# Expert results added straight into the output by scatters, one at a time

## The chip, the cores and the metric

The kernel runs on one core of a Trainium2 chip. The metric is the device time of one execution in microseconds (us), lower is better. The core has TensorE (PE; its weight loads are listed as PEld), VectorE (DVE), ScalarE (ACT), GpSimd (POOL) and SyncE (SP), which here only starts DMAs. Work that moves data between the chip's memory and the cores' own is done by 16 DMA engines.

## What is computed

A graph attention network of two layers over 6250 nodes with 256 features, and behind it a mixture of 8 experts of which each node takes two. What matters here is the second half:

```python
def _L0_ffn_ref(x, gate_w, gate_b, W1, b1, W2, b2):
    logits = xf @ gate_w + gate_b
    probs = jax.nn.softmax(logits, axis=-1)
    top2_vals, top2_idx = jax.lax.top_k(probs, 2)
    cw = zeros((N, Ee)).at[arange(N)[:, None], top2_idx].add(top2_vals)

    def step(acc, params):
        w1, bb1, w2, bb2, we = params
        h = jax.nn.gelu(xf @ w1 + bb1, approximate=False)
        y = h @ w2 + bb2
        return (acc + we[:, None] * y, None)
...
x = x + _L0_gnn_ref(_layernorm(x, axis=-1), edge_index, ...)
x = x + _L0_ffn_ref(_layernorm(x, axis=-1)[None], ...)[0]
```

The last line's left `x` is the FFN's incoming sum. Each row of the output is that sum plus two expert results, each times its share, which is a probability of the softmax.

## The kernel before

Nodes lie in 49 tiles of 128 rows (`NT`; the last has 106, `LAST`), in an order by number of edges, `kp.order`. The edge phase of the second layer finishes one tile after the other: VectorE writes the incoming sum into `mid`, SyncE stores it in the scratch tensor `kp.mid` (`store_mid`), and the normed row and the gate's logits stay in the core. Of the 49 tiles the first 20 (`DENSE`) pass through all experts within the edge phase, and their output is stored there (`out<-dense_total`). The other 29 (`TAIL`) are the case of this change.

`expert_phase` routes their 3690 rows. VectorE picks the two best experts of each row (`one`), ranks the rows of each expert with two products on TensorE, and so gets two slots of each row among 65 tiles of 128 slots (`SLOT_TILES`, `T`). ScalarE collects the rows in `fb.rows` (`move_y`), with the row's home address in one column more. GpSimd sends them with scatters into `kp.sent`: 29 times `send_first` and 29 times `send_second`, between which it rewrites the home column. `kp.sent` was filled with zeros before, so an empty slot has a home of 0, which is replaced by a spare row.

Then a loop over the 65 tiles of slots runs in software pipelining. Each engine has its steps written in a fixed order:

- SyncE: `load(k)`, the tile of slots from `kp.sent` into `xe`, of which there are two.
- TensorE, step k: `up(k+1)`, `turn_x(k+2)` (transposition of the input), `turn_h(k)` (transposition of the hidden tile), `down(k-1)`.
- VectorE, step k: `bias_h(k+1)`, `copy_h(k)`, `bias_y(k-1)` (result plus bias, into `ye`, of which there are two), `find_home(k+2)`.
- ScalarE, step k: `gelu(k)`, `copy_x(k+2)`.
- GpSimd, step k: `send(k+8)` (one second and one first send, until all 29 are out, which is 21 steps), `store(k)`: a scatter of the 128 result rows into the scratch tensor `kp.back`, at the homes in a ring of four columns.

`fb.pick`, the two shares of each row, are worked out by VectorE after the routing, with an exponential on ScalarE. The incoming sums come back from `kp.mid` in the loop (`load_mid`).

`combine_phase` is a block of its own behind the loop. For each of the 29 tiles SyncE loads the two results of each row from `kp.back`, ScalarE multiplies the second by its share, VectorE multiplies and adds the first and then adds the second, and ScalarE and GpSimd in turn store the tile in `out`.

Of the kernel before, what the change touches and what calls it, by code (L numbers as in the profile page):

```python
# [27 lines left out]
P = 128  # L28
N = 6250
# [113 lines left out]
def build(nc, x, src, dst, w1, a_src1, a_dst1, b1, w2, a_src2, a_dst2, b2,  # L143
          gate_w, gate_b, fw1, fb1, fw2, fb2, out):
    with ExitStack() as ctx:
# [14 lines left out]
        keep.spare = k("spare_home", [P, SLOT_TILES], F32)  # L160
# [16 lines left out]
        keep.sent = dram("sent", [STEPS * CLEAR, D + 1], F32)  # L177
        keep.back = dram("back", [(2 * TAIL + SLOT_TILES) * P, D], F32)
# [25 lines left out]
        with ExitStack() as ffn_ctx:  # L204
# [5 lines left out]
            fb.rows = fb.sb("tail_rows", [P, TAIL, D + 1], F32)  # L210
# [5 lines left out]
            expert_phase(nc, keep, fb, fw1, fw2, fb1, fb2)  # L216
            combine_phase(nc, keep, fb, out)
# [27 lines left out]
def start_phase(nc, kp, eb, x, src, dst, weights):  # L245
# [11 lines left out]
    with ExitStack() as ctx:  # L257
# [121 lines left out]
        with nc.Block(no_gpsimd_drain=True) as block:  # L379

            @block.gpsimd
            def _(pool):
# [33 lines left out]
                               allow_small_or_imprecise_dtypes=True).then_inc(const_done, 1)  # L416
                nc.gpsimd.iota(kp.home[:, :], [[2 * P, TAIL]], base=SLOT_TILES * P, channel_multiplier=2,
                               allow_small_or_imprecise_dtypes=True).then_inc(const_done, 1)
                nc.gpsimd.iota(kp.spare[:, :], [[P, SLOT_TILES]], base=0, channel_multiplier=1,
# [92 lines left out]
            def _(dve):  # L512
# [147 lines left out]
                def place_items():  # L660
# [3 lines left out]
                    nc.vector.tensor_copy(kp.order[:, :], kp.bank[5][0:1, 64:64 + NT])  # L664
                    in_halves = [kp.bank[5][0:PRO_SLOTS, 128 + 2 * o:130 + 2 * o] for o in range(2)]
# [92 lines left out]
            def _(pe):  # L758
# [64 lines left out]
                def place_items():  # L823
# [12 lines left out]
                    nc.tensor.matmul(kp.bank[5][0:1, 64:64 + NT], kp.ones[0:NT, 0:1], by_rank[:, :],  # L836
# [271 lines left out]
def edge_phase(nc, kp, eb, layer, heads, b1=None, x=None, b2=None, gate_w=None, gate_b=None, clear=None, ffn=None):  # L1108
# [19 lines left out]
    with ExitStack() as ctx:  # L1128
# [163 lines left out]
        zeros = b.sb(f"zeros_{layer}", [P, D + 1], F32)  # L1292
        zeros_ready = b.sem(f"zeros_ready_{layer}")
        sent_zeroed = b.sem(f"sent_zeroed_{layer}")
        with nc.Block(no_gpsimd_drain=True) as block:

            @block.sync
            def _(sp):
# [12 lines left out]
                def tile_at(k):  # L1311
                    return sp.value_load(kp.order[0:1, bass.ds(k, 1)], min_val=0, max_val=NT - 1)
# [26 lines left out]
                def dense(s, at):  # L1339
# [7 lines left out]
                    if number(s) and s == DENSE_AT + 1:  # L1347
                        sp.wait_ge(mid_out, 16 * GROUP)
                        for h in range(2):
                            load_total(0, h)  # L1350
# [37 lines left out]
                def store_mid(k):  # L1388
                    sp.wait_ge(mid_ready, k + 1)
                    sp.dma_start(kp.mid[bass.ds(k * P, P), :], mid[:, :]).then_inc(mid_out, 16)  # L1390
# [45 lines left out]
                else:  # L1436
# [5 lines left out]
                    sp.wait_ge(mid_out, 16 * NT)  # L1442
# [363 lines left out]
            def _(dve):  # L1806
# [118 lines left out]
                def begin_mid(k):  # L1925
                    dve.wait_ge(part_ready, k + 1)
                    dve.wait_ge(x_in, (k + 1) * 16)
                    if not number(k) or k >= 1:
                        dve.wait_ge(mid_out, k * 16)
# [216 lines left out]
def expert_phase(nc, kp, fb, fw1, fw2, fb1, fb2):  # L2146
# [6 lines left out]
    with ExitStack() as ctx:  # L2153
        b = kp.within(ctx)
        xe = b.sb("xe", [P, 2, D + 1], F32)
        home = b.sb("xe_home", [P, RING], I32)
        xet = b.sb("xet", [P, 2, D], F32)
# [12 lines left out]
        y_ready = b.sem("ye_ready")  # L2170
        home_ready = b.sem("home_ready")
        mid_in = b.sem("mid_back_in")
        y_out = [b.sem(f"ye_out{j}") for j in range(2)]
        top = b.sb("top", [P, TAIL], F32)
        prob = b.sb("prob", [P, TAIL, X], F32)
# [21 lines left out]
        homes_ready = b.sem("homes_ready")  # L2197
        y_moved = b.sem("tail_rows_moved")
# [21 lines left out]
        with nc.Block(no_gpsimd_drain=True) as block:  # L2220

            @block.sync
            def _(sp):
# [4 lines left out]
                def load(k, way, turn):  # L2228
                    j, after = way % 2, (way + 7) // 2
                    row = sp.value_load(fb.table_of[0:1, bass.ds(k + T, 1)], min_val=0, max_val=(T - 1) * P)  # L2230
                    if not early(k):
                        sp.wait_ge(x_turned, k - 1)
                        sp.wait_ge(home_ready, k - 1)
# [3 lines left out]

                def load_mid(t):
                    sp.dma_start(fb.rows[:, t, 0:D], kp.mid[bass.ds((t + DENSE) * P, P), :]).then_inc(mid_in, 16)

                def load_both(k, way, turn):
                    load(k, way, turn)
                    if way % 2 == 1:
                        load_mid(turn * 4 + way // 2)
# [5 lines left out]
                for k in range(8):  # L2250
                    load_both(k, k, 0)
# [394 lines left out]
```

## Time and profile before

| what | value |
|---|---|
| time, median of 3 runs | 4514.54 us (4512.98 to 4515.83) |
| profiled execution, span from first to last instruction | 4517.4 us |
| TensorE busy | 3511.2 us, 78% |
| VectorE busy | 2765.1 us, 61% |
| ScalarE busy | 2002.9 us, 44% |
| GpSimd busy | 3199.1 us, 71% |
| data moved | 678.71 MB, mean 150 GB/s |

The shares are means over stages with different limits. The edge phases take the time up to 4162 us, the routing and the expert loop that up to 4476 us, the combine phase the rest. The span stands for the profiled execution's own time; it lies 2.9 us (0.06%) above the median. In the rows, times are us from the span's start; a row of the timeline shows start, duration, engine, line, operation, output<-input and count, and in brackets the engine's idle time before it with what ended that. "issue" means that nothing in the profile was waited for.

### The profile page before, as it was taken

What the parts mean: (1) busy time and instruction counts of PE and PEld (TensorE: products, weight loads), DVE (VectorE), ACT (ScalarE), POOL (GpSimd) and SP (SyncE); (2) the same over time, 40 slices, a digit from 0 to 9 for tenths busy, and PEclk for the clock granted to TensorE, in tenths of its full rate; (3) what the DMA queues carried; (4) which work ended last, traced back from release to release, by engine and by line L of the source; (5) the groups of instructions that cost most, each with busy time, mean ns of one, the idle gap of its engine ahead of it and who ended that gap; (6) DMA issues with size and microseconds to landing.
All of it is one profiled execution on the core that took longest, in us unless ns stands there. A gap on an engine that the chain in (4) does not pass through costs nothing. (4 is left out here: it accounts for less than half of the span.)

```text
span 4517.4 us, 68106 instructions
## 1 busy us (share of the span) xinstructions
PE 3511.2 (78%) x14189; PEld 2444.3 (54%) x14190; DVE 2765.1 (61%) x8108; ACT 2002.9 (44%) x4381; POOL 3199.1 (71%) x3444
## 2 busy tenths in 40 slices
PE   7576676666676766666677998998998999995896
PEld 5354454544454544444455666665665666663564
DVE  6766666666666666665656555656655666565344
ACT  4333333333333333332335666666666666663222
POOL 5677777777777777775777777777777777774622
PEclk8677777777777777777677999999999999997898
DMA  5455555555555555553555565566555656655424
GB/s 153 135 137 139 140 141 139 137 141 139 139 141 139 136 140 140 139 139 98 141 147 155 168 174 171 174 173 173 174 171 171 174 168 179 174 160 186 138 84 143
DMA packets 332462, 678.71 MB, mean 150 GB/s; under 512 B 78379, under 2 KB 156045, under 8 KB 331932
## 3 DMA queue, kind: packets, MB, share of 16 engines
q0 software_dynamic: 162704, 446.85, 36.5%
q1 hardware_dynamic: 166903, 226.79, 16.9%
q10 hardware_dynamic: 2612, 2.36, 0.2%
q8 instruction: 89, 1.46, 0.1%
q14 instruction: 154, 1.25, 0.1%
HBM read 624.76 MB, written 58.95 MB: 151 GB/s over the span
## 5 line engine op out<-in xcount | busy, mean ns | idle before, releaser
L1463 POOL DMA_INDIRECT rows<-table,idx x3144 | 2972.1, 945 | 969.9 <-issue 911.7
L1693 PE MATMUL bank<-rows,hit 128*128 128x260 f32 (+1 forms) x6256 | 2037.1, 469 | 756.8 <-DVE acc L1893 725.4
L1693 PEld LDWEIGHTS bank<-rows,hit 128*128 128x128 f32 x6256 | 1367.6, 232 | 1281.1 <-DVE acc L1893 884.2
L1496 ACT ACTIVATE arg<-arg 128x32 f32<-128x32 f32 (+1 forms) x398 | 86.9, 218 | 1936.4 <-DVE arg L1850 1935.9
L1893 DVE TENSOR_TENSOR acc<-acc,bank 128x260 f32 (+1 forms) x1956 | 818.1, 418 | 100.1 <-PE bank L1693 22.1
L1843 DVE TENSOR_TENSOR arg<-rows,bank 128x32 f32<-128x32 f32 (+1 forms) x398 | 70.0, 176 | 906.4 <-DMA rows<-table,idx 904.2
L1858 DVE TENSOR_SCALAR hit<-bank,dst_at,edge_weight 128x128 f32<-128x128 f32 x1592 | 524.6, 402 | 21.2 <-ACT edge_weight L1502 21.0
L1863 DVE TENSOR_TENSOR rows<-rows,bank 128x1024 f32<-128x1024 f32 x398 | 466.1, 1211 | 2.0 <-ACT rows L1500 2.0
L1490 ACT ACTIVATE hit_t<-gap,ones 128x1024 bf16<-128x1024 bf16 x398 | 456.9, 1148 | 21.1
L1483 ACT ACTIVATE gap<-loc,minus_node 128x1024 bf16<-128x1024 bf16 x398 | 456.6, 1147 | 11.3 <-DMA loc<-loc_row 11.2
L1654 PEld LDWEIGHTS bank<-du,hit_t 128*128 128x128 bf16 x3136 | 250.4, 102 | 252.5 <-issue 167.8
L1654 PE MATMUL bank<-du,hit_t 128*128 x3136 | 319.3, 181 | 70.7 <-ACT hit_t L1490 62.0
L1748 PE MATMUL bank<-fw,fb 128*128 128x256 f32 x1280 | 333.1, 405 | 0.0
L1815 DVE TENSOR_TENSOR hit<-bank,dst_at 128x256 f32<-128x256 f32 x796 | 329.7, 415 | 0.0
L1732 PE MATMUL bank<-fw 128*128 (+1 forms) x640 | 316.4, 617 | 7.7 <-ACT fb L1559 7.2
L1748 PEld LDWEIGHTS bank<-fw,fb 128*128 128x128 f32 x1280 | 238.4, 196 | 81.4 <-issue 53.3
L1835 DVE TENSOR_REDUCE bank<-bank 128x64 f32<-128x192 f32 (+1 forms) x392 | 113.0, 288 | 270.6 <-PE bank L1693 258.9
L2290 POOL DMA_INDIRECT back<-ye,xe_home x65 | 62.5, 961 | 154.8 <-DVE xe_home L2415 131.1
L1732 PEld LDWEIGHTS bank<-fw 128*128 128x128 f32 x640 | 115.6, 193 | 99.5 <-issue 79.4
L2002 DVE SCALAR_TENSOR_TENSOR dense_total<-bank,dense_share_of_expert,dense_total 128x256 f32<-128x256 f32 x160 | 77.3, 483 | 137.7 <-PE bank L1748 136.4
L1559 ACT ACT_TABLE_LOAD x125 | 160.4, 1283 | 2.2
L1559 ACT ACTIVATE fb<-bank,dense_up_bias 128x512 f32<-128x512 f32 x160 | 109.5, 685 | 79.3 <-PE bank L1732 77.8
(373 smaller groups left out, 3030.9 us busy)
## 6 DMA issues: line engine op xcount, KB each, us to landing
loc<-loc_row SPq DMA_DIRECT2D x398, 256.0 KB, 3.5
rows<-table,idx POOLq DMA_INDIRECT x3144
fw<-in_L_ffn_W SPq DMA_DIRECT2D x96, 512.0 KB, 4.2
sent<-zeros SPq DMA_DIRECT2D x199, 42.2 KB
xe<-sent SPq DMA_DIRECT2D x65, 128.5 KB
got<-back SPq DMA_DIRECT2D x28, 256.0 KB, 5.5
table<-acc POOLq DMA_DIRECT2D x49, 130.0 KB
table<-acc SPq DMA_DIRECT2D x49, 128.5 KB, 2.4
```

Source lines behind the costliest of these rows:

```text
L1463: pool.indirect_dma_start(rows[:, way, n, 0:R], None, table, bass.IndirectOffsetOnAxis(idx[:, way, n:n + 1], 0)).then_inc(rows_in[way], 16)
L1483: nc.scalar.activation(gap[:, :], loc[:, way % 2, :], ACT.Abs, bias=kp.minus_node[:, 0:1]).then_inc(gap_ready, 1)
L1490: nc.scalar.activation(hit_t[:, way % 2, :, :].rearrange("p n e -> p (n e)"), gap[:, :], ACT.Relu, bias=kp.ones[:, 0:1], scale=-1.0).then_ ...
L1559: nc.scalar.activation(inner[:, c, :], dense_bank[:, 0:GROUP * P], ACT.Gelu, bias=up_b[:, e * CHUNKS + c:e * CHUNKS + c + 1]).then_inc(inn ...
L1654: last = nc.tensor.matmul(du_bank[:, n * 6 * H:(n + 1) * 6 * H], hit_t[:, way % 2, n, :], eb.du3[:, t, :, 0:2 * H], start=True, stop=True)
L1693: last = nc.tensor.matmul(sum_bank[(way + m) % 4][:, 0:R], hit[:, way, n, :], rows[:, way, n, 0:R], start=(n == UNITS[m][0]), stop=(n == U ...
L1732: last = nc.tensor.matmul(dense_bank[:, 0:GROUP * P], up_w[:, kc, c * P:(c + 1) * P], turned_y[:, kc, bass.ds(g * GROUP, GROUP), :].rearra ...
L1748: last = nc.tensor.matmul(dense_bank[:, 0:D], inner[:, c, i * P:(i + 1) * P], down_w[:, c, :], start=False, stop=(c == CHUNKS - 1))
L1815: nc.vector.tensor_tensor(hit[:, way, some, :], col.unsqueeze(1).to_broadcast([P, PAIR, P]), dst_at[:, way, some].unsqueeze(2).to_broadcas ...
L1858: last = nc.vector.tensor_scalar(hit[:, way, n, :], col, dst_at[:, way, n:n + 1], edge_weight[:, way % 2, n:n + 1], ALU.is_equal, ALU.mult)
L1863: nc.vector.tensor_tensor(r, r, weight[:, some, :].unsqueeze(3).to_broadcast([P, PIECE, H, D // H]), ALU.mult).then_inc(scaled, 1)
L1893: nc.vector.tensor_tensor(kp.acc[:, t, 0:R], kp.acc[:, t, 0:R], sum_bank[(way + m) % 4][:, 0:R], ALU.add).then_inc(added[m], 1)
```

## The change

The combine phase is gone. The edge phase stores each tile's incoming sum twice, in `kp.mid` and at its place in `out` (`store_mid` waits for both, so its counts double). A row is sent with two columns more instead of one: its home plus one, and its share; GpSimd rewrites the share between the two sends. The shares are worked out ahead of the ranks, from the logits' maxima: the first is the reciprocal of the sum of exponentials, the second the exponential of the difference times the first. In the loop VectorE finds the home with two instructions (an empty slot gets a row of the first tile, with a share of 0), ScalarE copies the share column and later multiplies the biased result by it (`weigh_y`), and GpSimd scatters the result with `compute_op=ALU.add` into `out`. A row can be named by two scatters, and each scatter waits for the one before to have landed.

```diff
                 def store_mid(k):
+                    t = tile_at(k)
                     sp.wait_ge(mid_ready, k + 1)
+                    if number(k) and k == NT - 1:
+                        sp.dma_start(out[k * P:N, :], mid[0:LAST, :]).then_inc(mid_out, 16)
+                    else:
+                        sp.dma_start(out[bass.ds(t * P, P), :], mid[:, :]).then_inc(mid_out, 16)
                     sp.dma_start(kp.mid[bass.ds(k * P, P), :], mid[:, :]).then_inc(mid_out, 16)
...
                 def send_second(t):
...
-                    nc.gpsimd.iota(fb.rows[:, t, D:D + 1], [[0, 1]], base=(SLOT_TILES + 2 * t) * P + 1, channel_multiplier=2,
-                                   allow_small_or_imprecise_dtypes=True).then_inc(home_moved, 1)
+                    nc.gpsimd.tensor_copy(fb.rows[:, t, D + 1:D + 2], fb.pick[:, t, 1:2]).then_inc(home_moved, 1)
...
                 def store(k):
                     way = k % RING
                     pool.wait_ge(home_ready, k + 1)
                     pool.wait_ge(y_ready, k + 1)
-                    pool.indirect_dma_start(kp.back, bass.IndirectOffsetOnAxis(home[:, way:way + 1], 0),
-                                            ye[:, way % 2, :], None).then_inc(y_out[way % 2], 16)
+                    if k >= 1:
+                        pool.wait_ge(y_added, 16 * k)
+                    pool.indirect_dma_start(out, bass.IndirectOffsetOnAxis(home[:, way:way + 1], 0),
+                                            ye[:, way % 2, :], None, compute_op=ALU.add).then_inc(y_added, 16)
...
                 def bias_y(k, j, pair):
                     e = expert(k)
                     dve.wait_ge(down_done, k + 1)
                     if not early(k):
-                        dve.wait_ge(y_out[j], pair * 16)
+                        dve.wait_ge(y_added, (k - 1) * 16)
                     nc.vector.tensor_tensor(ye[:, j, :], kp.bank[6 + j][:, 0:D], fb.b2[:, e, :], ALU.add
-                                            ).then_inc(y_ready, 1)
+                                            ).then_inc(y_biased, 1)
...
                     if not number(k) or k >= RING:
-                        dve.wait_ge(y_out[j], (pair - 1) * 16)
-                    nc.vector.tensor_scalar(home[:, way:way + 1], xe[:, j, D:D + 1],
-                                            kp.spare[:, k:k + 1] if number(k) else kp.spare[:, bass.ds(k, 1)], None, ALU.max
-                                            ).then_inc(home_ready, 1)
+                        dve.wait_ge(y_added, (k - RING + 1) * 16)
+                    nc.vector.scalar_tensor_tensor(home[:, way:way + 1], empty[:, :], -1.0, xe[:, j, D:D + 1],
+                                                   ALU.add, ALU.add).then_inc(home_ready, 1)
...
+                dve.wait_ge(exp_ready, 2)
+                done.then_wait(nc.vector.tensor_reduce(sum_of[:, :], prob[:, :, :], AX.X, ALU.add))
+                nc.vector.reciprocal(fb.pick[:, :, 0], sum_of[:, :]).then_inc(picks_ready, 1)
+                dve.wait_ge(picks_ready, 1)
+                tt(fb.pick[:, :, 1], second_arg[:, :], fb.pick[:, :, 0], ALU.mult).then_inc(picks_ready, 1)
+                nc.vector.tensor_copy(fb.rows[:, 0:TAIL, D + 1], fb.pick[:, :, 0]).then_inc(homes_ready, 1)
                 dve.wait_ge(ranked, 1)
...
+                def weigh_y(k, way):
+                    j = way % 2
+                    act.wait_ge(y_biased, k + 1)
+                    nc.scalar.activation(ye[:, j, :], ye[:, j, :], ACT.Copy, scale=share[:, way:way + 1]
+                                         ).then_inc(y_ready, 1)
...
-                steps(act, T, step)
-
-
-def combine_phase(nc, kp, fb, out):
...
```

Two places show how the instructions stand. On ScalarE, at the end of the expert loop, there stood before a gelu (`hid`) and a copy of the input (`xet`) per step, and then the combine phase's weighing:

```order
L2531 ACTIVATE hid<-hid 128x512
L2527 COPY xet<-bank 128x256
L2531 ACTIVATE hid<-hid 128x512 x2
L2220 UNCONDITIONAL_BRANCH
L2595 UNCONDITIONAL_BRANCH
L2600 ACTIVATE got<-got,pick 106x256
L2600 ACTIVATE got<-got,pick 128x256 x3
```

On ScalarE at the same place now, up to the end of its program:

```order
L2553 ACTIVATE hid<-hid 128x512
L2542 COPY xe_share<-xe 128x1
L2543 COPY xet<-bank 128x256
L2548 ACTIVATE ye<-ye,xe_share 128x256
L2553 ACTIVATE hid<-hid 128x512
L2548 ACTIVATE ye<-ye,xe_share 128x256
L2553 ACTIVATE hid<-hid 128x512
L2548 ACTIVATE ye<-ye,xe_share 128x256 x2
L2232 UNCONDITIONAL_BRANCH
```

A weighing of the result (`ye`) has come between each gelu and the next, also where no copy stands between them any more.

On GpSimd, in one of the 21 steps of the expert loop that still send rows, there stood before a scatter of results (`back`), the rewriting of the home column, and the two sends:

```order
L2290 DMA back<-ye,xe_home 15744x256
L2272 IOTA tail_rows 128x1
L2277 DMA sent<-tail_rows,slot 8358x257
L2266 DMA sent<-tail_rows,slot 8358x257
L2290 DMA back<-ye,xe_home 15744x256
```

On GpSimd in such a step now:

```order
L2293 DMA out<-ye,xe_home 6250x256
L2274 COPY tail_rows<-pick 128x1
L2278 DMA sent<-tail_rows,slot 8358x258
L2268 DMA sent<-tail_rows,slot 8358x258
L2293 DMA out<-ye,xe_home 6250x256
```

The order is the same; the scatter's target is now the output itself, and a copy of the share stands for the iota.

## Rows read from the trace of the kernel before

**Rows 1.** Stretch of the loop: us, busy of each engine, clock, DMA share, GB/s

```profile
4298.00:4467.00 169.00, 168.23 (x736) 117.76 (x735) 75.96 (x164) 41.07 (x82) 38.68 (x41) 1.00 0.25 77
```

**Rows 2.** Timeline of one step late in the expert loop

```profile
4459.34 0.47 PEld L2334 LDWEIGHTS bank<-ident,hid 128*128 128x128 f32 x4
...
4459.89 1.89 PE L2346 MATMUL bank<-fw,hidt 128*128 x8
...
4460.27 0.63 ACT L2531 ACTIVATE hid<-hid 128x512 f32<-128x512 f32 x1 [0.24 <-DVE hid L2392]
...
4461.93 0.42 DVE L2406 TENSOR_TENSOR ye<-bank,fb 128x256 f32<-128x256 f32 x1 [1.10 <-PE bank L2346]
...
4463.11 0.96 POOL L2290 DMA_INDIRECT back<-ye,xe_home  x1 [3.13 <-DVE xe_home L2415]
...
4463.44 0.47 PEld L2334 LDWEIGHTS bank<-ident,hid 128*128 128x128 f32 x4
...
4463.64 0.69 DVE L2392 TENSOR_TENSOR hid<-bank,fb 128x512 f32<-128x512 f32 x1 [1.17 <-PE bank L2325]
```

**Rows 3.** Timeline of the loop's last step and of the end

```profile
4469.39 0.57 PEld L2334 LDWEIGHTS bank<-ident,hid 128*128 128x128 f32 x4
...
4469.91 0.42 DVE L2406 TENSOR_TENSOR ye<-bank,fb 128x256 f32<-128x256 f32 x1 [0.88 <-PE bank L2346]
...
4471.09 0.96 POOL L2290 DMA_INDIRECT back<-ye,xe_home  x1 [2.92 <-DVE ye L2406]
...
4473.32 0.96 POOL L2290 DMA_INDIRECT back<-ye,xe_home  x1 [1.27 <-DVE ye L2406]
...
4475.04 0.96 POOL L2290 DMA_INDIRECT back<-ye,xe_home  x1 [0.77 <-DVE ye L2406]
```

**Rows 4.** Line of the result scatter, all 65: from issue to landing

```profile
DMA to landing us min/median/max: 2.4/2.4/4.8
```

**Rows 5.** Timeline of GpSimd in a step that still sends rows

```profile
4235.36 0.97 POOL L2290 DMA_INDIRECT back<-ye,xe_home  x1 [0.45 <-issue]
...
4238.04 0.96 POOL L2266 DMA_INDIRECT sent<-tail_rows,slot  x1 [0.30 <-issue]
...
4239.56 0.97 POOL L2290 DMA_INDIRECT back<-ye,xe_home  x1 [0.56 <-issue]
```

**Rows 6.** Stretches of 0.1 us after a scatter: first and last with DMA traffic

```profile
4464.60:4464.70 0.10, 0.10 (x2) 0.07 (x2) 0.10 (x1) 0.10 (x1) 0.00 (x0) 1.00 0.90 328
...
4464.90:4465.00 0.10, 0.10 (x2) 0.10 (x1) 0.03 (x1) 0.09 (x1) 0.00 (x0) 1.00 0.65 246
```

**Rows 7.** DMA issues by line, with count and median us to landing

```profile
raw<-src_windows,win_i POOLq DMA_INDIRECT x14, 3.4
```

**Rows 8.** Timeline: ScalarE releasing TensorE, and ScalarE's weighing in the combine phase

```profile
4159.84 0.37 ACT L1546 COPY tile_yt<-bank 128x256 f32<-128x256 f32 x1 [0.26 <-PE bank L1703]
...
4160.26 0.93 PEld L1713 LDWEIGHTS bank<-gate,tile_yt 128*128 128x128 f32 x4 [0.86 <-ACT tile_yt L1546]
...
4488.74 0.91 ACT L2600 ACTIVATE got<-got,pick 128x256 f32<-128x256 f32 x2 [0.65 <-DVE tail_rows L2622]
...
4508.46 0.51 ACT L2600 ACTIVATE got<-got,pick 128x256 f32<-128x256 f32 x1 [0.49 <-DMA got<-back]
```

**Rows 9.** Timeline of VectorE in the routing

```profile
4169.65 0.23 DVE L2442 TENSOR_SCALAR route_tmp<-route_tmp,valid 128x8 f32<-128x8 f32 x1
...
4171.16 0.64 DVE L2444 TENSOR_TENSOR_SCAN cum<-scan_goes_on,bank 128x232 f32<-128x232 f32 x1 [1.28 <-PE bank L2352]
...
4184.71 0.40 DVE L2495 TENSOR_REDUCE top<-prob 128x29 f32<-128x232 f32 x1 [1.11 <-ACT prob L2540]
...
4185.14 0.34 DVE L2496 RECIPROCAL top<-top 128x29 f32<-128x29 f32 x1
```

**Rows 10.** Timeline of the edge phase's end

```profile
4150.86 6.81 SPq L1390 DMA_DIRECT2D mid_x<-tile_mid  x2
...
4161.85 0.17 ACT L1550 COPY logits<-bank 128x8 f32<-128x8 f32 x1 [1.64 <-PE bank L1716]
```

More of the change, by code:

```diff
@@ L215, in build @@
             fb.bias_in = fb.sem("ffn_bias_in")
[L216 to L217 removed]
+            expert_phase(nc, keep, fb, fw1, fw2, fb1, fb2, out)
 class Buffers:
@@ L1311, in tile_at @@
                 def tile_at(k):
-                    return sp.value_load(kp.order[0:1, bass.ds(k, 1)], min_val=0, max_val=NT - 1)
+                    last = NT - 1 if number(k) and k == NT - 1 else NT - 2
+                    return sp.value_load(kp.order[0:1, bass.ds(k, 1)], min_val=0, max_val=last)
                 def load_up(e, n):
@@ L2143, in _, with expert_phase @@
                     dve.wait_ge(turn_ready, NT)
-def expert_phase(nc, kp, fb, fw1, fw2, fb1, fb2):
+def expert_phase(nc, kp, fb, fw1, fw2, fb1, fb2, out):
     X = EXPERTS
@@ L2301, in _ @@
                     store(k)
-                for j in range(2):
-                    pool.wait_ge(y_out[j], 16 * len(range(j, T, 2)))
+                pool.wait_ge(y_added, 16 * T)
             @block.tensor
@@ L2491, in _ @@
                 nc.vector.tensor_copy(fb.table_of[:, :], kp.bank[3][0:1, 0:2 * T]).then_inc(table_ready, 1)
-                done.then_wait(nc.vector.tensor_reduce(top[:, :], fb.logits[:, :, :], AX.X, ALU.max))
-                tt(tmp[:, :, :], fb.logits[:, :, :], over_e(top[:, :]), ALU.subtract).then_inc(arg_ready, 1)
-                dve.wait_ge(exp_ready, 1)
-                done.then_wait(nc.vector.tensor_reduce(top[:, :], prob[:, :, :], AX.X, ALU.add))
-                done.then_wait(nc.vector.reciprocal(top[:, :], top[:, :]))
-                done.then_wait(tt(prob[:, :, :], prob[:, :, :], over_e(top[:, :]), ALU.mult))
-                for a in range(2):
-                    done.then_wait(tt(tmp[:, :, :], prob[:, :, :], one[:, a, :, :], ALU.mult))
-                    done.then_wait(nc.vector.tensor_reduce(fb.pick[:, :, a], tmp[:, :, :], AX.X, ALU.add))
                 dve.wait_ge(table_ready, 1)
+                dve.wait_ge(spare_ready, 1)
                 find_home(0, 0, 0)
@@ L2526, in copy_x @@
                         act.wait_ge(up_done, k - 1)
+                    if not number(k) or k >= RING:
+                        act.wait_ge(y_ready, k - RING + 1)
+                    nc.scalar.copy(share[:, way:way + 1], xe[:, j, D + 1:D + 2])
                     nc.scalar.copy(xet[:, j, :], kp.bank[j][:, 0:D]).then_inc(xet_ready, 1)
+                def weigh_y(k, way):
+                    j = way % 2
+                    act.wait_ge(y_biased, k + 1)
+                    nc.scalar.activation(ye[:, j, :], ye[:, j, :], ACT.Copy, scale=share[:, way:way + 1]
+                                         ).then_inc(y_ready, 1)
                 def gelu(k, j):
@@ L2541, in _, with step @@
+                nc.scalar.activation(second_arg[:, :], second_arg[:, :], ACT.Exp).then_inc(exp_ready, 1)
+                for t in range(3, TAIL):
+                    move_y(t)
                 copy_x(0, 0)
                 copy_x(1, 1)
-                def step(k, j, pair):
-                    gelu(k, j)
+                def step(k, way, turn):
+                    gelu(k, way % 2)
                     if not number(k) or k + 2 < T:
-                        copy_x(k + 2, j)
-                steps(act, T, step)
@@ L2625 @@
+                        copy_x(k + 2, (way + 2) % RING)
+                    if not number(k) or k >= 1:
+                        weigh_y(k - 1, (way - 1) % RING)
+                steps(act, T, step, RING)
+                weigh_y(T - 1, (T - 1) % RING)
 _INS = ['x', 'src', 'dst', 'L0_gnn_W1', 'L0_gnn_att_src1', 'L0_gnn_att_dst1', 'L0_gnn_b1', 'L0_gnn_W2',
```

154 lines of the change are left out of this document (53 added, 101 removed).

## The prediction

> **What bounds the kernel now.** I read the stages first. From 4298 to 4467 us TensorE is busy 168.23 of 169 us at a granted clock of 1.00 (the 2.4 GHz level), with the DMA engines at 0.25 [rows 1]: the expert stage is a TensorE loop. Then the timeline of one step: the transposition of the hidden tile, which heads TensorE's half of a step, recurs at 4459.34 and 4463.44, so a step is **4.10 us** [rows 2]. GpSimd issues one scatter per step (4463.11) and is far from busy there; but in the first 21 steps it also sends rows out, and then has only 0.56 us before the scatter, of which 0.30 is its least gap between two DMAs [rows 5]: it stands 0.26 us below the bound. Last, the end: the last scatter starts at 4475.04, and from there to the span's end at 4517.4 lie **42.4 us** in which no matmul runs: reload, weigh, add, store [rows 3].
>
> **The change, part by part, against the span of 4517.4 us.** The profiled execution stands 2.9 us above the median of the runs; I carry the difference over to the median unchanged.
>
> *Removed: the combine stage.* The 42.4 us go. In their place stands the landing of the last scatter.
>
> *Price of one adding scatter.* No operation of this kind is in the trace. The plain one lands 2.4 us after its start (4.8 at most) [rows 4]. For the one that started at 4463.11 the DMA engines begin at 4464.6 and end at about 4465.0 [rows 6], so 1.5 us are preparation, about 0.45 data and 0.45 receipt. An adding scatter must also read the output rows and can only write after that. Lower bound 2.4 (the read fully hidden). Upper bound: a whole gather ahead of it; the gather of windows lands in 3.4 [rows 7], less its own 0.96 of issue, which makes 2.4 + 2.4 = 4.8. I take 2.4 + 0.45 (the data twice) + 0.45 (a reading latency as long as the write's receipt) = **3.3 us**, nearer to the lower row because preparation isn't done twice and 16 engines with 8 rows each have room to overlap.
>
> *Waiting for the one before.* GpSimd may start scatter k only when k-1 has landed. After VectorE's result ended at 4470.33 GpSimd's DMA began at 4471.09, 0.76 later; with nothing to wait for the gap is 0.30 [rows 3, 5]. So landing to next start is 0.4 to 0.76 us, and a link of the chain is C = 3.3 + 0.6 = **3.9 us** (ends 2.8 and 5.6). It lies under the step of 4.10: hidden. That is the step on which everything rests. If C exceeds the step, the chain takes over: the first scatter (4214.86 before, some 1.35 later now by the two paragraphs below) starts at 4216.2, and the span becomes 4216.2 + 64 C + landing, about 4215.9 + 65 C. This passes my sum at C = 4.17, the time of before at C = 4.64, and each 0.1 beyond is 6.5 us.
>
> Here the Trainium skill speaks against the change: "DMA: Bandwidth & Descriptors", section "Latency and other measured facts", gives an HBM access as 0.2 us on average and 2 us under high load, and its rules for accumulating transfers say that the destination is read first and written later. By an estimate from that page one access more makes 3.05 us at low and 4.85 at high load, so the chain would be hidden by the low figure and would set the time by the high one. No row prices that read; the DMA engines' share of 0.25 in the loop [rows 1] is on the side of the low figure.
>
> *Weighing on ScalarE.* 65 instructions of 128x256 by 0.51 us, two of them 0.91, so the next begins 0.40 later [rows 8]. ScalarE has room, but order matters: the weighing of tile k-1 now stands ahead of the gelu of tile k+1, and it waits for the biased result. Before, that gelu began at 4460.27; now: bias ends 4462.35 [rows 2], +0.04 to ScalarE, +0.40, gelu 0.63, +0.05 to TensorE (4160.21 to 4160.26 [rows 8]) = 4463.47, where the transposition began at 4463.44. A cover of 2.5 us is used up, and a loop of transposition, down product, bias, weighing and gelu closes at 4.13 us. I take 0.05 us per step as the cost (bounds 0 and 0.3, the latter what GpSimd needs between two instructions [rows 5], should TensorE need as much after each wait), 63 times: **+3 us**. The scatter itself starts 0.55 later in its step; the next paragraph but one counts that.
>
> *Routing.* The shares move ahead. VectorE gets a subtraction of 0.40, a small one of about 0.2 and an addition of 0.15 ahead of the selection: **+0.8 us** with gaps. Reduction (0.40), reciprocal (0.34), product and copy (0.2 each) fall behind the selection at 4169.65, where VectorE waits 1.28 us for the ranks anyway [rows 9]: nothing, unless ScalarE's exponentials come late. Their table load has some 4 us. The later pass that is removed ran while the rows were under way: no gain. GpSimd's iota becomes a copy of 128 values: nothing.
>
> *The drain.* In the last step no other product hides the loop: the gelu of tile 64 waits for the weighing of tile 62, which moves the transposition at 4469.39 to 4470.33 + 0.04 + 0.40 + 0.63 + 0.05 = 4471.45, 2.1 later, and scatter 63 from 4473.32 to 4473.32 + 2.1 + 0.55 = 4475.95. Scatter 64 then waits for it: 4475.95 + 3.9 = **4479.85** instead of 4475.04 [rows 3].
>
> *Second store of the FFN's input.* 49 stores more on the DMA queue, one per tile, beside a loop that is paced by gathers. The last one counts: it was issued by 4157.67 and the stage ended with ScalarE's logits at 4162.02 [rows 10], 4.3 us of cover for a store of about 2.4: 0.3 us, bounds 0 and 3 (106 rows can be spread worse than 128).
>
> *Second wait on VectorE.* The home of tile k+2 waits until scatter k-2 has landed. Behind it stands the next bias at 4463.64 [rows 2]. Scatter k-2 is weighed a step earlier (4458.25 by the step's length) and lands at 4458.25 + 0.55 + 0.76 + 3.3 = 4462.9, before that. Nothing up to a landing of 3.8.
>
> **Sum:** last start 4479.85 + 0.8 + 3 + 0.3 = 4483.95; landing 3.3 and 0.1: 4487.35. That is 30 us below 4517.4, so 4514.5 - 30 = **4484.5 us**.
>
> **Rivals.**
> A, the chain rules (ends on the other side). Place: GpSimd's wait for the scatter before. Against it 3.9 below 4.1; for it, that the price has no row and that its upper end, 5.6, lies well above. Between C = 4.2 and 4.6 the span is 4489 to 4515: a gain partly lost. From C = 4.78, that is a landing of some 4.1 us, the kernel is slower by over 0.2%; C = 5 gives 4541 (time 4538), C = 5.6 gives 4580. By the skill's figure for high load it would be this case, with C near 5.4 and 4567.
> B, the gelu behind the weighing. Place: ScalarE's queue. At 0.15 to 0.3 us per step it costs 9 to 19 us instead of 3: time 4491 to 4501. For it, that the margin is 0.03 us by four modelled ends; against it, that TensorE's matmuls overlap at that point.
> C, nothing at all is lost in the loop and the adding scatter costs 2.6: 4478 to 4480.
>
> **How the numbers follow.** Forecast 0.46; B 0.12; A with part of the gain left, time up to 4505, 0.10; A about break-even, 4505 to 4524, 0.08; A slower 0.20; C 0.04. A measurement of this kernel can tell about 0.2% (9 us) from no change. Faster: 0.46 + 0.12 + 0.10 + 0.04 = 0.72; same 0.08; slower 0.20. The range leaves out most of C below and chains beyond C = 5 above: 4479 to 4538.
>
> **What would show it.** Right: scatters in the later steps begin 4.1 to 4.2 us apart, GpSimd waits for ScalarE's weighing and not for the DMA, TensorE stays above 95% at clock 1.00, and about 12 us lie between the last matmul and the end. Wrong by A: the landing of the scatters reads above 3.6 us, GpSimd's wait ends with the DMA, VectorE and TensorE idle behind it in every step. Wrong by B: TensorE idles in every step ahead of the transposition of the hidden tile, released by ScalarE. Wrong in the small terms: the first scatter starts more than 2 us after 4214.86, or the stage before ends later than 4162.3.

## The result and the profile after

The changed kernel takes 4524.32 us (median of 11 runs, 4520.02 to 4528.61), the kernel before 4516.39 (11 runs, 4512.98 to 4518.30). The ratio is **1.0016**, with a 95% interval of 1.0009 to 1.0024: slower by some 7 us where a gain of 30 was forecast. Of the three cases that the chances spoke of (faster, within 0.2%, slower) it is by its ratio the middle one, which had 0.08; the interval reaches into the slower one. The time lies inside the stated range of 4479 to 4538, but only because the range was kept wide for a chain that is too long: the forecast itself, 4484.5, is 39.8 us off.

The combine stage is gone, and what it gave went into the loop. This is the stretch of the windows view that [rows 1] shows of before; columns as there, for the kernel after:

```profile
4298.00:4467.00 169.00, 158.93 (x645) 102.54 (x644) 71.61 (x180) 52.66 (x142) 59.09 (x40) 1.00 0.36 58
```

TensorE, busy 168.23 us of the 169 before, is busy 158.93 at the same clock of 1.00, and the view counts 645 matmuls where it counted 736. Of GpSimd's 40 instructions 36 are scatters of results, 56.11 us by the same view of that line alone; before, all 41 were, in 38.68: the loop is slower and the instruction longer. The DMA engines' share is 0.36 where it was 0.25. The line of the adding scatter, from the views of that line (its duration in ns, minimum, median and maximum, then its landing) of the kernel after, against 961 ns on average and [rows 4] before:

```profile
L2293 POOL DMA_INDIRECT out<-ye,xe_home x65: 1554/1555/1647, 4212.6 to 4514.9; - x65
...
DMA to landing us min/median/max: 3.6/3.8/5.1
```

So an adding scatter holds GpSimd for 1.55 us instead of 0.96, and lands after 3.8 instead of 2.4 us. What the 3.8 consist of can be read as [rows 6] was: stretches of 0.1 us after the scatter of 4463.67, the first and the last with its traffic, kernel after:

```profile
4465.70:4465.80 0.10, 0.10 (x2) 0.10 (x1) 0.00 (x0) 0.00 (x0) 0.00 (x0) 1.00 0.68 31
...
4466.90:4467.00 0.10, 0.10 (x2) 0.10 (x1) 0.10 (x2) 0.00 (x0) 0.00 (x0) 1.00 0.25 31
```

The DMA engines begin 2.1 us after the start (1.5 before), are at work for some 1.25 us (about 0.45), and the landing releases VectorE 0.45 us later (as before). So of the 1.4 us more, 0.6 lie ahead of the traffic, as much as GpSimd's instruction grew, and 0.8 in the traffic. The scatter of 4496.59 and, in e1, that of 4440.13 read the same within 0.1 us.

One step late in the loop, timeline of the kernel after, beside [rows 2]:

```profile
4457.23 0.42 DVE L2409 TENSOR_TENSOR ye<-bank,fb 128x256 f32<-128x256 f32 x1 [1.75 <-PE bank L2349]
...
4457.69 0.51 ACT L2548 ACTIVATE ye<-ye,xe_share 128x256 f32<-128x256 f32 x1 [2.96 <-DVE ye L2409]
...
4458.03 0.16 DVE L2423 SCALAR_TENSOR_TENSOR xe_home<-xe_empty,xe 128x1 int32<-128x1 f32 x1 [0.26 <-DMA out<-ye,xe_home]
4458.10 0.61 ACT L2553 ACTIVATE hid<-hid 128x512 f32<-128x512 f32 x1
...
4458.92 0.47 PEld L2337 LDWEIGHTS bank<-ident,hid 128*128 128x128 f32 x4
4458.95 1.55 POOL L2293 DMA_INDIRECT out<-ye,xe_home  x1 [3.12 <-ACT ye L2548]
...
4459.81 1.99 PE L2349 MATMUL bank<-fw,hidt 128*128 x8 [0.18 <-issue]
...
4461.95 0.42 DVE L2409 TENSOR_TENSOR ye<-bank,fb 128x256 f32<-128x256 f32 x1 [1.54 <-PE bank L2349]
...
4463.67 1.55 POOL L2293 DMA_INDIRECT out<-ye,xe_home  x1 [3.17 <-ACT ye L2548]
```

From bias to bias is 4.72 us, from scatter to scatter 4.72, where it was 4.10. Two things stand behind the scatter of 4458.95, and they end 0.17 us apart: the landing of the scatter before it, which lets VectorE compute a home at 4458.03, and ScalarE's weighing, which ends at 4457.69 + 0.51 = 4458.20. GpSimd starts 0.75 us after the later one. (GpSimd's row names ScalarE, the later of the two. Over all 65 scatters GpSimd's idle time ends with VectorE's home, which the landing releases, 33 times, and with ScalarE's weighing 12 times.)

The first 21 steps have a limit of their own. GpSimd in one of them, timeline of the kernel after, beside [rows 5]:

```profile
4222.22 1.60 POOL L2293 DMA_INDIRECT out<-ye,xe_home  x1 [0.30 <-issue]
4223.24 0.79 POOL L2274 COPY tail_rows<-pick 128x1 f32<-128x1 f32 x1
4224.31 0.98 POOL L2278 DMA_INDIRECT sent<-tail_rows,slot  x1 [0.28 <-POOL tail_rows L2274]
4225.59 0.98 POOL L2268 DMA_INDIRECT sent<-tail_rows,slot  x1 [0.30 <-issue]
4226.95 1.59 POOL L2293 DMA_INDIRECT out<-ye,xe_home  x1 [0.37 <-issue]
```

GpSimd is never idle there beyond gaps of 0.28 to 0.37 us: the scatter and the copy that overlaps its end take 1.81 us (4222.22 to 4224.03), two sends and three gaps the rest. The step shown is 4.73 us, 4.65 with gaps of 0.30 throughout, where 4.10 was the step; the median of the 21 is 4.67.

The chain of waits that ended last (start, us, what), kernel after, shows the limit pass from one to the other:

```profile
4303.22 3.74 DMA out<-ye,xe_home
...
4469.19 1.99 PE bank L2349 x8
4471.18 1.72 PE bank L2328 x4
4473.11 0.51 PE bank L2337 x4
4473.63 0.34 issue
4473.97 1.99 PE bank L2349 x8
...
4482.54 3.78 DMA out<-ye,xe_home
4486.51 0.66 issue
4487.17 3.85 DMA out<-ye,xe_home
...
4510.51 3.63 DMA out<-ye,xe_home
4514.21 0.71 issue
4514.92 1.55 POOL out L2293
```

Until 4307 it runs through GpSimd's scatters and sends, then through TensorE's products with an "issue" of 0.2 to 0.3 in most steps (4469.19 to 4473.97 is 4.78 us, a step), and from 4482 on through scatters again. The chain names TensorE there, not ScalarE, since TensorE's instructions follow each other without a recorded wait. What points to ScalarE is the gelu: it ends 0.13 us ahead of the transposition's first weight load (median of 13 steps from 4335 to 4395), where it ended 2.54 us ahead in the kernel before. e2 and e3 below test it.

**Where the gain went.** The scatters run from 4212.65 to 4514.92: 302.3 us for 64 steps, 4.72 each, where before 64 steps went from 4214.86 to 4475.04 in 260.2. That is 42.1 us more. Behind the last scatter lie 4519.0 - 4514.92 = 4.1 us where 42.4 lay: 38.3 us less. From the first scatter on the kernel is 3.8 us longer by these two executions. The place of the first scatter moves between 4209 and 4225 from profile to profile of kernels whose edge stage is nearly the same, and the edge stage's end with it (ScalarE's last logits start between 4155.5 and 4171.8), so the rest of the 7 us isn't assigned.

### The profile page after: what moved, and what is told of

Its sections match the earlier page's. It is cut to its first block and busy times, and to the rows that moved or that the text cites. A ratio compares the mean times of both kernels' runs of the same rounds, so it can differ in the third digit from the quotient of the medians.

```text
span 4519.0 us, 68175 instructions
## 1 busy us (share of the span) xinstructions
PE 3533.0 (78%) x14189; PEld 2441.8 (54%) x14190; DVE 2748.4 (61%) x8115; ACT 2021.6 (45%) x4483; POOL 3235.1 (72%) x3427
## 5 line engine op out<-in xcount | busy, mean ns | idle before, releaser
L2293 POOL DMA_INDIRECT out<-ye,xe_home x65 | 102.0, 1570 | 155.3 <-DVE xe_home L2423 94.7
```

## Experiments

The theory that the trace of after suggested: **three limits lie close together**, GpSimd's own work of 4.65 us in the first 21 steps, ScalarE's loop (bias, weighing, gelu, transposition, down product) at 4.7, and the chain of scatters at 3.8 + 0.75 = 4.55; taking one away shows the next. Rivals: the adding scatter alone sets the time, or the order on ScalarE alone does.

**e1: the weighing one tile later.** ScalarE weighs tile k-2 after the gelu of k and ahead of the copy, rather than tile k-1 ahead of the gelu of k+1.

```diff
                     gelu(k, way % 2)
+                    if not number(k) or k >= 2:
+                        weigh_y(k - 2, (way - 2) % RING)
                     if not number(k) or k + 2 < T:
                         copy_x(k + 2, (way + 2) % RING)
-                    if not number(k) or k >= 1:
-                        weigh_y(k - 1, (way - 1) % RING)
 
                 steps(act, T, step, RING)
+                weigh_y(T - 2, (T - 2) % RING)
                 weigh_y(T - 1, (T - 1) % RING)
```

> Edit: on ScalarE the weighing of tile k-2 stands behind the gelu of tile k, instead of the weighing of tile k-1 ahead of the gelu of tile k+1; nothing else. Theory L (layers): three limits lie close together above the 4.10 us of before, namely GpSimd's own work in the 21 steps that send rows (4.66 us), the loop over ScalarE's queue (4.65 to 4.74) and the chain of adding scatters (landing 3.7 + 0.76 = 4.45). With the second one gone the late steps fall to 4.45 to 4.5, the first 21 stay at 4.66: 44 x 0.2 = 9 us less, 4515 us (4510 to 4519). Rival A (the chain of scatters alone sets the pace): no change, 4524. Rival B (ScalarE's queue alone): steps of 4.1, 4495 to 4500.

Measured: 4514.88 us beside 4514.14 of the kernel before on that chip, ratio 1.0004 (0.9995 to 1.0013). Two scatters late in the loop, timeline of e1:

```profile
4440.13 1.57 POOL L2293 DMA_INDIRECT out<-ye,xe_home  x1 [3.07 <-DVE xe_home L2423]
...
4443.90 0.16 DVE L2423 SCALAR_TENSOR_TENSOR xe_home<-xe_empty,xe 128x1 int32<-128x1 f32 x1 [1.86 <-DMA out<-ye,xe_home]
...
4444.65 1.56 POOL L2293 DMA_INDIRECT out<-ye,xe_home  x1 [2.95 <-DVE xe_home L2423]
```

The landing comes 3.77 us after the start (4443.90), the next scatter 0.75 later: a step of 4.52, and 4.57 is the median of the late ones. Now the landing is late and ScalarE is not. In the first 21 steps the median stays at 4.66. Both as the theory has it.

**e2 and e3: a plain scatter in the same place**, with the changed order (e2) and with e1's order (e3). The wait for the scatter before stays; the sum is left out, each result overwrites its output row.

```diff
-                                            ye[:, way % 2, :], None, compute_op=ALU.add).then_inc(y_added, 16)
+                                            ye[:, way % 2, :], None).then_inc(y_added, 16)
```

> Edit: the scatter writes instead of adding, every wait stays; the sum over the two experts and the incoming sum are left out of the output. Theory L: issue falls from 1.55 to 0.96 and landing from 3.8 to 2.4, so GpSimd's limit goes to 4.1 and the chain's to 3.2, but ScalarE's loop stays at 4.65 to 4.74 in every step: 4517 to 4523 us. Rival A: steps of 4.1, about 4485. Rival B: as theory L here.

> Both edits: a writing scatter and the weighing behind the gelu. Theory L: all three limits are at or below TensorE's 4.10 us, so the sum of the prediction without its two failing terms should come out, 4483 to 4487 us. Rival A gives the same. If the steps stay above 4.2 something else of the change lengthens the loop (the two instructions for the home, the copy of the share, the wait of the loads).

Measured: e2 4517.34 us, ratio 1.0006 (0.9997 to 1.0016); e3 4481.61 us, ratio **0.9928** (0.9913 to 0.9943). The line view of e2:

```profile
L2293 POOL DMA_INDIRECT out<-ye,xe_home x65: 957/962/987, 4225.3 to 4526.3; - x65
...
DMA to landing us min/median/max: 2.4/2.4/4.7
```

Issue and landing are those of before. GpSimd's timeline of e2, late in the loop:

```profile
4456.43 0.96 POOL L2293 DMA_INDIRECT out<-ye,xe_home  x1 [3.76 <-ACT ye L2548]
4461.07 0.96 POOL L2293 DMA_INDIRECT out<-ye,xe_home  x1 [3.67 <-ACT ye L2548]
4465.92 0.96 POOL L2293 DMA_INDIRECT out<-ye,xe_home  x1 [3.89 <-ACT ye L2548]
```

And of e3, late in the loop and at its end:

```profile
4468.20 0.96 POOL L2293 DMA_INDIRECT out<-ye,xe_home  x1 [3.14 <-ACT ye L2548]
4472.30 0.96 POOL L2293 DMA_INDIRECT out<-ye,xe_home  x1 [3.14 <-ACT ye L2548]
...
4483.49 0.96 POOL L2293 DMA_INDIRECT out<-ye,xe_home  x1 [2.25 <-DMA out<-ye,xe_home]
4486.69 0.96 POOL L2293 DMA_INDIRECT out<-ye,xe_home  x1 [2.23 <-DMA out<-ye,xe_home]
```

With a plain scatter and the changed order most steps are still 4.63 to 4.86: the order on ScalarE alone holds them. With the order mended as well they are 4.10, and the gelu ends 2.54 us ahead of the transposition again. So the prediction's sum comes out once its two failed terms are taken away; the time is 1.4 us below the range that was expected. The four cases side by side, with the ratio to the kernel before and, from one execution each, the time from the end of ScalarE's last logits in the edge phase to the end of the span. It leaves out the edge phase, whose length differs by up to 16 us between profiles:

| | plain scatter | adding scatter |
|---|---|---|
| changed order | e2: 1.0006, 357.3 us | kernel after: 1.0016, 358.7 us |
| e1's order | e3: 0.9928, 317.6 us | e1: 1.0004, 354.6 us |

The kernel before has 355.4 us. Under e1's order the adding costs 4514.88 - 4481.61 = 33.3 us; under the changed order only the difference of the ratios, 0.0010 or some 5 us, since the other limit stands some 0.1 us beside it.

**e4: the expert's register ahead of the wait.** In the step above, TensorE needs 0.89 us from the transposition's weight load to the down product (4458.92 to 4459.81), where before it needed 0.55 [rows 2], and the row reads "issue". The idea: TensorE loads the number of the tile's expert into a register ahead of each down product; while it lags behind its queue, that load is done early, and when it waits for the gelu in every step, it is not. The edit moves the load ahead of the transposition's wait.

```diff
-                def down(k, j, pair):
+                def down(k, j, pair, e=None):
...
-                    e = expert(k)
+                    e = expert(k) if e is None else e
...
+                    e = expert(k - 1) if not number(k) or k >= 1 else None
...
-                        down(k - 1, 1 - j, pair - 1 + j)
+                        down(k - 1, 1 - j, pair - 1 + j, e)
```

> Edit: TensorE loads the register that names the expert of the down product ahead of the hidden tile's transposition, so ahead of the wait for the gelu, instead of behind it; ScalarE's order stays. Theory L, with the register load as what makes ScalarE's loop 4.7 instead of the 4.13 of the sum: the gap of 0.4 to 0.6 us ahead of the down product closes, ScalarE's loop falls to 4.2 to 4.3 and the chain of scatters (4.45 to 4.5) takes over: 4515 us (4510 to 4519), as with the order changed. If the gap is TensorE's refill and not the register load: no change, 4524.

Measured: 4516.93 us, ratio 1.0006 (0.9997 to 1.0015). Timeline of e4:

```profile
4441.11 0.42 PEld L2337 LDWEIGHTS bank<-ident,hid 128*128 128x128 f32 x4 [0.42 <-ACT hid L2554]
...
4441.60 1.89 PE L2349 MATMUL bank<-fw,hidt 128*128 x8
...
4442.09 0.16 DVE L2424 SCALAR_TENSOR_TENSOR xe_home<-xe_empty,xe 128x1 int32<-128x1 f32 x1 [1.97 <-DMA out<-ye,xe_home]
...
4442.84 1.55 POOL L2293 DMA_INDIRECT out<-ye,xe_home  x1 [3.07 <-DVE xe_home L2424]
```

The "issue" ahead of the down product is gone (0.49 us from load to product), and the edit moves nothing but the register load, so the load was it. Why it was hidden before is the idea above and not shown: the profile has no rows of register loads. The transposition now visibly waits for ScalarE (0.42 us in the first row). The late steps fall to 4.58 on the mean only, because the landing is now the late one. That is the chain again, from another side.

**e5: adding without waiting.** e1's order, and each scatter adds to rows of its own in two scratch tensors, so that none has to wait for the one before; VectorE makes those rows' numbers in place of the homes, and its own two waits count in two semaphores as in the kernel before. The sum in the output is left out.

```diff
...
-                    if k >= 1:
-                        pool.wait_ge(y_added, 16 * k)
-                    pool.indirect_dma_start(out, bass.IndirectOffsetOnAxis(home[:, way:way + 1], 0),
-                                            ye[:, way % 2, :], None, compute_op=ALU.add).then_inc(y_added, 16)
+                    into = kp.x_padded if k < NT else kp.mid
+                    pool.indirect_dma_start(into, bass.IndirectOffsetOnAxis(home[:, way:way + 1], 0),
+                                            ye[:, way % 2, :], None, compute_op=ALU.add).then_inc(y_out[way % 2], 16)
...
```

> Edits: the weighing behind the gelu, and the adding scatter goes to rows that no other scatter names (in two scratch tensors), so that no scatter waits for another one; the sum in the output is left out. What remains of the chain's cost is the issue of 1.55 us. Theory L: the late steps are TensorE's 4.10 us, the first 21 are GpSimd's 4.66: 12 us more than with the writing scatter and 1.4 for the last landing, 4493 to 4497 us. If the adding scatters slow the loop in another way than by the chain (their traffic, their hold on GpSimd), the late steps stay above 4.2 and the time above 4500.

Measured: 4494.69 us, ratio **0.9957** (0.9941 to 0.9972). Late in the loop, GpSimd's timeline of e5:

```profile
4439.33 1.55 POOL L2294 DMA_INDIRECT mid_x<-ye,xe_home  x1 [2.43 <-ACT ye L2556]
4443.43 1.56 POOL L2294 DMA_INDIRECT mid_x<-ye,xe_home  x1 [2.55 <-ACT ye L2556]
```

The first 21 steps stay at 4.65 and the later ones fall to 4.11 (medians). e1, e3 and e5 were not all measured on one chip, so the prices go by the ratios: the wait for the scatter before costs 1.0004 - 0.9957 = 0.0047, some 21 us of e1's time, and the longer instruction by itself 0.9957 - 0.9928 = 0.0029, some 13, of which 21 x (4.68 - 4.21) = 9.9 lie in the first 21 steps (the means of e5 and e3 there). The adding scatter is as long here (line views, 1555 ns and 3.8 us to landing), so that it is not waiting in a row that makes it slow.

**e7: half the rows.** e5 with 64 instead of 128 rows in each scatter; half of the results are left out.

```diff
-                    pool.indirect_dma_start(into, bass.IndirectOffsetOnAxis(home[:, way:way + 1], 0),
-                                            ye[:, way % 2, :], None, compute_op=ALU.add).then_inc(y_out[way % 2], 16)
+                    pool.indirect_dma_start(into, bass.IndirectOffsetOnAxis(home[0:P // 2, way:way + 1], 0),
+                                            ye[0:P // 2, way % 2, :], None, compute_op=ALU.add).then_inc(y_out[way % 2], 16)
```

> As the run with rows of its own for each scatter, but only the first 64 of the 128 rows of a tile are scattered; the others are left out. If the price of adding is paid per row, the issue falls from 1.55 to 0.8 to 1.0 us and the landing from 3.8 to about 2.7; if it is fixed per DMA, the issue stays near 1.5.

Measured: one time of 4490.1 us. Line view of e7:

```profile
L2294 POOL DMA_INDIRECT x_padded<-ye,xe_home x49: 1409/1415/1486, 4216.1 to 4422.7; - x49
...
DMA to landing us min/median/max: 3.0/3.1/5.2
```

Half the rows save 0.14 us of 1.55 on GpSimd and 0.7 of 3.8 to the landing. Most of the instruction's time doesn't go with the rows. By these numbers two scatters of 64 rows would hold GpSimd for 2.8 us in place of 1.55. How much of the 0.59 over the plain one is fixed isn't settled, since a plain scatter of 64 rows was not run.

**e6 and e9: relief for GpSimd, two ideas that failed.** e6 is e1 with one send per step over 42 steps instead of two over 21. e9 is e6 with a small instruction of GpSimd's own (an iota of 128 values) behind the wait for the scatter before, in the hope that GpSimd would start the scatter sooner behind it than behind a DMA's landing.

```diff
                 for k in range(T):
-                    send(k + FIRST)
+                    t = FIRST + k // 2
+                    if k % 2 == 0 and t < TAIL:
+                        send_second(t)
+                    if k % 2 == 1 and t + SENDS < TAIL:
+                        send_first(t + SENDS)
                     store(k)
```

and in e9, behind `pool.wait_ge(y_added, 16 * k)`:

```diff
+                        nc.gpsimd.iota(tick[:, :], [[0, 1]], base=0, channel_multiplier=0,
+                                       allow_small_or_imprecise_dtypes=True).then_inc(ticked, 1)
+                        pool.wait_ge(ticked, k)
```

> Edits: the weighing behind the gelu, and the sends that ran with the first 21 steps are spread over 42, one send per step instead of two. Theory L: GpSimd's own work per step falls from 4.66 to about 3.3 us, so the chain of adding scatters rules in every step with 4.5 to 4.6: 21 x 0.1 = 2 us less than with the order alone, 4510 to 4515. If the chain's link itself gets shorter without two sends behind each scatter, more.

> The same as the run with spread sends, and in addition GpSimd takes the wait for the scatter before on a small iota of 128 values, whose own semaphore then releases the scatter. In the trace an iota or copy starts 0.1 us after a landing, takes 0.14 to 0.2, and a send's DMA starts 0.28 after it, 0.52 in all, where the scatter itself starts 0.76 after the landing. If that holds the link falls from 4.55 to about 4.3, 64 x 0.24 = 15 us: 4494 to 4504. If the 0.76 belongs to GpSimd's start on a DMA whatever releases it, the link grows by 0.2 to 0.3: 4525 to 4535.

Measured: e6 4516.46 us, ratio 1.0002 (0.9993 to 1.0011); e9 4520.47 us, ratio 1.0009 (1.0000 to 1.0018). Both lie outside what was expected of them (4510 to 4515, and 4494 to 4504 or 4525 to 4535). In e6 the first 21 steps fall from e1's mean of 4.76 to 4.58, which is 3.8 us. The later ones keep their median (4.56 for 4.57), but their mean rises from 4.60 to 4.65, by four single steps of 5.6 to 6.0, which takes 2.4 us of it back. In two of the four the scatter starts 1.66 and 1.76 us behind the landing in place of 0.75, with "issue" as the reason or none that the trace shows; why stays open. The kernel before has such steps too, one of 5.75 at 4397.50; there the next is 2.56 and nothing is lost, since TensorE sets the pace. A chain of scatters doesn't get such a delay back. Timeline of e9, two scatters and what stands between them on GpSimd, with VectorE's row that the same landing releases:

```profile
4443.83 1.56 POOL L2298 DMA_INDIRECT out<-ye,xe_home  x1 [0.53 <-POOL tick L2295]
...
4447.36 0.16 DVE L2432 SCALAR_TENSOR_TENSOR xe_home<-xe_empty,xe 128x1 int32<-128x1 f32 x1 [1.66 <-DMA out<-ye,xe_home]
4447.49 0.12 POOL L2295 IOTA tick<- 128x1 f32 x1 [2.11 <-DMA out<-ye,xe_home]
4448.15 1.57 POOL L2298 DMA_INDIRECT out<-ye,xe_home  x1 [0.53 <-POOL tick L2295]
```

The landing lets VectorE start at 4447.36; the iota starts 0.13 us later, takes 0.12, and the scatter starts 0.53 us behind it, at 4448.15. From landing to scatter that is 0.79 us (also the median of the late steps) where it was 0.75 without the iota. So most of the gap lies between the scatter and whatever released it, and a nearer releaser doesn't take it away. The step shown, 4.32, is short because its landing came early; the median of the late steps is 4.63.

**e8: without the second store** of the FFN's incoming sum, the counts of the waits halved to match; that sum is left out of the output.

```diff
...
-                    if number(k) and k == NT - 1:
-                        sp.dma_start(out[k * P:N, :], mid[0:LAST, :]).then_inc(mid_out, 16)
-                    else:
-                        sp.dma_start(out[bass.ds(t * P, P), :], mid[:, :]).then_inc(mid_out, 16)
...
```

> Edit: the changed kernel without the second store of the incoming sum in the edge phase (the output then lacks that sum); all else stays. By the prediction's term (0.3 us, bounds 0 and 3) the time is that of the changed kernel, 4521 to 4525 us. If the 49 stores hold up the edge phase or its end, it is more than 4 us below: under 4520.

Measured: 4532.67 us beside 4524.56 of the kernel before on that chip, ratio 1.0017 (1.0008 to 1.0027), the same ratio as with the store (1.0016). The expected times were written for a chip on which the kernel before takes 4516, so the ratio is what tells. The 49 stores cost nothing that can be measured; the interval is 9 us wide, so it can't tell 0.3 us from 3.

None of these that computes the whole result is faster than the kernel before. What e5 points to, adding without a wait between tiles of the same expert (a token stands at most once in an expert's tiles), wasn't tried; nor were e1's and e4's edits together.

## Why the prediction was wrong

- **The adding scatter's price** is the first step that failed. It was taken as 3.3 us to the landing "because preparation isn't done twice". The landing is 3.8. The traffic was sized well: 1.25 us for the 1.35 that the sum had for data twice and the read. What failed is the preparation, kept at 1.5 us; it measured 2.1, and GpSimd's own instruction grew with it (1.55 against 0.96). The bounds, 2.4 and 4.8, held.
- **The link of the chain**, "the step on which everything rests": 3.3 + 0.6 = 3.9 became 3.8 + 0.75 = 4.55 (e1). Both parts were too small: of the gap's two ends, 0.4 and 0.76, the row that measured a wait, 0.76, was right. The chain came out above the step of 4.10 instead of below. The condition was right all the same: the break-even was put at 4.64, and e1, whose 64 steps take 4.65 on the mean, has the time of before.
- **GpSimd in the first 21 steps** is the same miss carried no further: it was read as 0.26 us below the bound, and an instruction that is 0.59 longer breaks it. No term of the sum has it; it costs 9.9 us even without the wait (e5 against e3).
- **The weighing on ScalarE** is the second step that failed, and independent of the first. The sum has 0.05 us per step, the rival B up to 0.3; e2 shows late steps of 4.70 on the mean with a plain scatter, 0.6 above 4.10. The mechanism was named rightly, the loop of bias, weighing, gelu and transposition that closes at 4.13; its links by the rows of one step of the kernel after, against those of before: gelu to transposition 0.82 for 0.68, transposition to down product 0.89 for 0.55, down product to bias 2.14 for 2.04, and 0.01 elsewhere, together 0.59. The cover of 2.5 us was used up as the text said (0.13 is left of it). The largest of the longer links is a register load that cost little before (e4). The links were taken from a trace in which TensorE didn't wait for this loop.
- **The Trainium skill's figure**, from "DMA: Bandwidth & Descriptors", section "Latency and other measured facts" (an HBM access of 0.2 us on average, 2 us under high load), gave estimates of 3.05 and 4.85 us to the landing. The measured 3.8 lies between. Without the 0.6 us by which the preparation grew it is 3.2, and the traffic grew by 0.8 us where the estimates have 0.65 (0.45 of data and 0.2) and 2.45: near the low one.
- **Rivals.** A as priced (the chain alone) and B as priced (0.15 to 0.3 per step) each tell a part. Neither said that both limits would come out within 0.1 us of each other, so that undoing either one alone gains little (by the ratios, e1 some 5 us and e2 some 5). The signs named for A came (a landing above 3.6, GpSimd waiting for it). The sign named for B, TensorE idle ahead of the transposition, did not show in the trace of after; its place is ahead of the down product, and only in e4 does the transposition wait.
- **Right:** the removal. The end lies 4.1 us behind the last scatter (3.4 forecast, with the shorter landing), and e3 has 4481.61 us. No cost of the second store is seen (e8). The second wait on VectorE stands at its limit: "nothing up to a landing of 3.8" is what the landing is. VectorE waits there for 0.26 us in the step shown and for 1.86 in that of e1, and it holds up nothing in e5, whose late steps are 4.11 with the same landing.
- **Right: the routing.** Timeline of VectorE, kernel after, beside [rows 9]:

```profile
4169.94 0.64 DVE L2464 TENSOR_TENSOR_SCAN cum<-scan_goes_on,bank 128x232 f32<-128x232 f32 x1 [0.27 <-PE bank L2355]
```

The scan's wait fell from 1.28 to 0.27 us: the shares' instructions stand in it, as forecast. From the end of ScalarE's logits to the scan's start it is 9.63 us for 9.14 before, 0.5 more where 0.8 was taken. And the edge stage ended no later in this execution, by the counterpart of the last of [rows 10]; since that row moves by 16 us between profiles, it decides nothing about 0.3 us:

```profile
4160.14 0.17 ACT L1553 COPY logits<-bank 128x8 f32<-128x8 f32 x1 [1.63 <-PE bank L1719]
```

In numbers: the sum had 4483.95 - 4216.2 = 267.8 us from first to last scatter, and the profile has 302.3. These 34.5 us are the whole error of the loop; the landing adds 0.7, and the first scatter came 3.6 us earlier than forecast in this execution. That leaves some 8 us of the 39.8 to the median that the profile doesn't assign.

## What to carry to other kernels

A loop that runs at one engine's limit hides a great deal of slack of the others, and a change that lengthens two other loops can bring both to the limit at once: price every loop through the step (each engine's own work, each cycle of waits, each chain of transfers), not only the one that the change is about. Links that are read off a trace in which nobody waited for them can come out too short: here they added up to 4.13 us and measured 4.72, the most of it by a register load that cost little while TensorE ran without waiting. A chain also pays in full for each single delay that a loop with slack makes up in its next step. Where an instruction of a new form decides, its issue on the engine and its landing are two prices, and both want a bound.

## What the runs showed of the hardware

- An indirect DMA that adds (128 rows of 1 KB) holds GpSimd 1.55 us and lands 3.8 us after its start; the plain one 0.96 and 2.4. With 64 rows the adding one takes 1.41 and 3.1. Ahead of the traffic lie 2.1 us (plain 1.5), the traffic takes 1.25 (0.45), the rest to the landing 0.45 in both.
- From the landing of one adding scatter to the start of the next lie 0.75 us, and from the end of a small instruction of GpSimd's own 0.53 (e9), where a plain send follows its copy by 0.28.
- A copy of 128 values reads 0.79 us where it begins in the last 0.6 us of an adding scatter's issue, where the same copy behind a plain one read 0.20 (e3); it ended 0.2 us after the scatter, so that it cost the step little.
- A load of a register on TensorE ahead of the down product: from weight load to product 0.89 us in the step of after, 0.49 with the load moved ahead of the wait (e4), and 0.55 before, where the load stood in the same place and TensorE was busy throughout.
